# One broadcast product on VectorE becomes four products with a per-partition scalar

## What was changed

The one instruction that multiplies the 128x512 one-hot with t, broadcast along the free axis, becomes four `tensor_scalar` instructions, one for each chunk, which take t from one column as a per-partition scalar. The same products are written; the semaphore is raised by the last of the four.

```diff
                 dve.wait_ge(hot, g + 1)
                 dve.wait_ge(t_ready, g + 1)
-                dve.tensor_tensor(scores[:, 0, :, :], onehot[:, j % 4, :, :],
-                                  t_edge[:, j % 4, :, 0:1].to_broadcast([P, GROUP, P]), ALU.mult).then_inc(scored[0], 1)
+                for c in range(GROUP):
+                    last = dve.tensor_scalar(scores[:, 0, c, :], onehot[:, j % 4, c, :], t_edge[:, j % 4, c, 0:1], None,
+                                             ALU.mult)
+                last.then_inc(scored[0], 1)
                 yield
```

## The computation

```python
Wh = (x @ W_w + W_b).reshape(N, H, D)              # H = 2 heads, D = 128
s = jnp.einsum('nhd,d->nh', Wh, a_src)
t = jnp.einsum('nhd,d->nh', Wh, a_dst)
e = jax.nn.leaky_relu(s[src] + t[dst], negative_slope=0.2)
m = jax.ops.segment_max(e, src, num_segments=N)
ex = jnp.exp(e - m[src])
denom = jax.ops.segment_sum(ex, src, num_segments=N)
alpha = ex / denom[src]
agg = jax.ops.segment_sum(alpha[:, :, None] * Wh[dst], src, num_segments=N)
```

## Where the time went without the edit

| What | Value |
|---|---|
| median of three runs | 8464.31 us |
| the profiled execution, its own time | 8464.96 us |
| span of the profiled execution | 8463.2 us |
| busy, whole span: TensorE, VectorE, ScalarE, GpSimd | 5938.2, 5712.4, 2421.3, 5743.5 us |
| attention pass, stretch 1800 to 2600 us: TensorE, VectorE, ScalarE, GpSimd busy | 771.05, 675.84, 701.98, 618.14 us of 800 |
| the same stretch: granted TensorE clock, share of the DMA engines | 1.00, 0.37 |
| VectorE product of the first head (L1641), stretch 2200 to 3800 us | 299 instructions, 206.8 us, 692 ns each |
| ScalarE waiting for the powers from VectorE (ahead of L1537), same stretch | 162.3 us before 299 instructions |
| VectorE waiting for gathered rows (ahead of L1628), same stretch | 249.1 us before 299 instructions |

### Profiler output for the unedited kernel

How to read it: one execution, slowest core, us unless ns; L and a number is a source line. 1 busy time by engine, 2 the same in 40 slices (tenths; PEclk the granted TensorE clock), 3 DMA queues, 4 the chain that set the end, 5 groups by cost and what they waited for, 6 DMA issues and landing times. The chain is left out here.

```text
span 8463.2 us, 128148 instructions
## 1 busy us (share of the span) xinstructions
PE 5938.2 (70%) x26169; PEld 4124.4 (49%) x26169; DVE 5712.4 (67%) x19082; ACT 2421.3 (29%) x8424; POOL 5743.5 (68%) x5670
## 2 busy tenths in 40 slices
PE   4366656999999999996566666666675666666664
PEld 3244435666666666664444444444444444444443
DVE  3788974888888888888555555555545555555556
ACT  0000002888888888883000000000030000000002
POOL 0267764777777777770677777777727777777775
PEclk9755558999999999998777888777798888888887
DMA  0000004333333333336444444444363444444444
GB/s 19 11 3 2 2 2 142 100 99 99 99 99 99 99 99 99 99 99 226 118 117 119 117 118 118 117 118 117 114 208 116 118 118 117 118 117 118 117 118 135
DMA packets 446223, 861.32 MB, mean 102 GB/s; under 512 B 110729, under 2 KB 279090, under 8 KB 446085
## 3 DMA queue, kind: packets, MB, share of 16 engines
q0 software_dynamic: 263072, 684.51, 28.8%
q1 hardware_dynamic: 143374, 137.38, 5.3%
q10 hardware_dynamic: 39703, 38.59, 1.3%
HBM read 766.06 MB, written 94.02 MB: 102 GB/s over the span
## 5 line engine op out<-in xcount | busy, mean ns | idle before, releaser
L1407 POOL DMA_INDIRECT rows_s<-through,wanted_s x3328 | 3151.2, 947 | 1052.1 <-issue 1012.3
L1872 PE MATMUL part_s<-rows_s,onehot_s 128*128 128x257 f32 (+1 forms) x6656 | 2254.3, 497 | 1633.2 <-DMA rows_s<-through,wanted_s 1626.8
L1872 PEld LDWEIGHTS part_s<-rows_s,onehot_s 128*128 128x128 f32 x6656 | 1553.2, 244 | 2255.1 <-issue 1490.6
L1407 POOL DMA_INDIRECT rows<-table,wanted x1760 | 1819.4, 1034 | 546.3 <-issue 530.3
L1902 DVE SCALAR_TENSOR_TENSOR acc<-part_s,share,acc 128x256 f32 x1664 | 805.4, 484 | 854.4 <-PE part_s L1872 819.8
L1905 DVE TENSOR_TENSOR acc<-acc,part_s 128x257 f32 x1664 | 704.7, 424 | 963.1 <-PE part_s L1872 940.3
L1841 ACT ACTIVATE own_T_s<-side_T_s 128x256 f32<-128x256 f32 x196 | 75.3, 384 | 3931.5 <-PE side_T_s L1853 3542.8
L1542 ACT ACTIVATE weighted<-rows,weighted 128x128 f32<-128x128 f32 x3520 | 1076.2, 389 | 14.2
L1590 PE MATMUL part<-weighted,onehot_g 128*128 128x258 f32 x3520 | 1036.8, 422 | 0.2 <-ACT weighted L1542 0.2
L1889 DVE TENSOR_SCALAR onehot_s<-ramp,spot 128x128 f32<-128x128 f32 x3328 | 1023.8, 308 | 0.0
L703 POOL DMA_INDIRECT list<-moved_w,address_w x416 | 633.0, 1522 | 341.2 <-DVE moved_w L943 154.2
(11 more groups left out here) (286 smaller groups left out, 6598.4 us busy)
## 6 DMA issues: line engine op xcount, KB each, us to landing
rows_s<-through,wanted_s POOLq DMA_INDIRECT x3328, 2.7
rows<-table,wanted POOLq DMA_INDIRECT x1760, 2.8
own<-table SPq DMA_DIRECT2D x14, 896.0 KB, 9.2
x<-total ACTq DMA_DIRECT2D x14, 896.0 KB, 8.4
through<-through_e ACTq DMA_DIRECT2D x14, 896.0 KB, 4.1
own_in_s<-x SPq DMA_DIRECT2D x98, 128.0 KB
rest<-own_r_s ACTq DMA_DIRECT2D x98, 128.0 KB
rest_m<-rest SPq DMA_DIRECT2D x14, 896.0 KB, 7.0
```

The source lines that it names most:

```text
L1407: pool.indirect_dma_start(out=k.rows[:, at, 0:width], out_offset=None, in_=table[:, :], in_offset=bass.IndirectOffsetOnAxis(ap=k.wanted[:, ...
L1872: pe.matmul(part[:, c, 0:WIDE], onehot[:, j % 4, c, :], k.rows[:, r * GROUP + c, 0:WIDE], start=True, stop=True).then_inc(summed, 1)
```

## Measured

Faster: a run takes 1.8% less time than it did.

The changed kernel takes 8314.89 us (median of four runs, 8310.25 to 8316.59) against 8463.56 us for the kernel before in the same session. The ratio is 0.9824, 95% interval 0.9806 to 0.9841: 149 us faster.

What follows compares the result with a forecast made beforehand. The prediction took GpSimd's indirect DMAs in the attention pass as the bound: 8464 us less 153 us of gather stretch, plus 20 us given back by ScalarE, made about 8330 us, with a range of 8295 to 8420 us.

Steps and rivals of the forecast that it cites:

- GpSimd sets the pace of the attention pass: Attention pass: GpSimd's 1760 indirect DMAs take 1819.4 us plus 546.3 us of issue, 5.38 us for each of 440 groups.
- The term of 153 us: Attention-pass gathers: removing L1641 removes the stretch, (1034 - 947) ns x 1760 = 153 us, all on the path.
- just what one stretched gather in four gives: Attention-pass gathers: the mean of 1034 ns against 947 ns in later passes fits one stretched gather in four.
- VectorE's longer product would vanish in its waiting: VectorE in each attention group: four instructions add 0.15 to 0.2 us, absorbed by 0.88 us of waiting for gathered rows.
- The 20 us that ScalarE was to give back: ScalarE, busy 702 of 800 us, waits for powers that come 0.15 us later; some 20 us of the gain is lost.
- a VectorE instruction with two operands from SBUF keeps GpSimd waiting, and tensor_scalar does not: Gathers beside VectorE: the two-operand product at L1641 stretches one from 0.95 to 1.34 us; tensor_scalar would cause no stretch.
- the 512-element one-hot, with two operands, might slide onto the start of a gather: One-hot of L1635 in the attention pass: sliding onto a gather's start would lose most of the gain.

## Looking back

### Why the prediction was right, and which of its reasons was wrong

The main cause of the outcome: before, in nearly every one of the 440 groups one of GpSimd's four gathers was held up until VectorE's long product ended, by 0.35 us in the mean (0.95 us becoming 1.34 us in the group shown). The change removes nearly all of the hold, as it cuts the product into short pieces: the pass's gathers fell from 1819.4 to 1667.0 us, 152 us, and the kernel became 149 us faster (8463.56 to 8314.89 us). The predicted time of 8330 us, range 8295 to 8420, holds it.

- That GpSimd sets the pace of the attention pass was right. Its gathers and the time between them filled the pass before and after, and in four variants besides the change the kernel gained 88 to 133 us of gathering and 90 to 130 us of time.
- The term of 153 us, from a mean gather of 1034 ns against 947 ns in the other passes, was right: the mean is now 947 ns. (That the mean was "just what one stretched gather in four gives" holds only roughly: the shown gathers would give (3 x 0.95 + 1.34) / 4 = 1.05 us, as the shown one was among the longer.)
- That VectorE's longer product would vanish in its waiting was right. The product went from 0.69 to 0.88 us, and VectorE's wait for rows from 374.4 to 135.4 us.
- The 20 us that ScalarE was to give back was the term mis-sized: the gathers lost 152 us and the kernel 149, so at most some 4 us were given back. ScalarE's wait for powers shrank from 162.3 us for 299 groups to 105.6 us for 280, 0.54 to 0.38 us a group, so ScalarE still had room.
- The reason given for the hold was wrong in one half: "a VectorE instruction with two operands from SBUF keeps GpSimd waiting, and tensor_scalar does not". A single 128x512 tensor_scalar in its place (with the first chunk's t for all four) holds the gather as well (a gather of 1.12 us for 0.95, to the end of the product), and that kernel gained 90 us, not 149. And four 128x128 products that keep both operands gained 130 us. What counts is how long the one instruction has still to run at the moment 0.13 us into a gather, a value fitted to the trace and called the gather's step here. Cutting the product did most of it, 133 of the 152 us of gathering; the scalar form, faster by element, did the rest as far as the gathers show, though the two kernels' times have overlapping intervals. By the prediction's own reason the single tensor_scalar would have done as well. That the new form came in four short pieces counted in the prediction only as a cost to VectorE, and it was luck that the change had them. The passes that follow, with their 3328 tensor_scalars of 128x128 and gathers of 947 ns, had been read as evidence on the kind of operand, but they only showed that short ones do no visible harm.
- The prediction feared that the 512-element one-hot, with two operands, might slide onto the start of a gather and hold that instead. It stayed nearly harmless because of its place: in a stretch of 400 us it began 0.22 to 0.41 us after a gather's start, before and after the change. In the pass of the kernel before it covered a gather's step four times, and those four gathers were held to its end, the longest 1.26 us, so the fear was well founded. The same long product, only moved so that mostly 0.10 and not about 0.35 us of it were left at the gather's step, gained 107 us, which shows that place and remainder decide.

What stays open: that 0.13 us into a gather is where GpSimd first reads or writes SBUF is inferred from the fit; no run shows what it does there. And once the one-hot is four instructions, VectorE halts for some 3 to 4 us in each turn of its loop of eight groups. Every such halt has 8 KB transfers of an "instruction" DMA queue inside it (306 packets in that kernel, 46 in the kernel before), so VectorE probably waits for instructions; that, and whether the longer loop or the addresses from registers bring it about, is not shown.

### What to carry to other kernels

Where GpSimd's indirect DMAs set the pace, compare their mean duration between passes: a group of equal gathers with a longer mean hides a few that were held, and the timeline shows under which VectorE instruction. Cut that instruction into short ones, or move it, so that little of it is left when a gather begins; changing the kind of operand alone is not the cure. Then look at the next engine: with the one-hot cut as well the gathers stayed short (955 ns in the mean), and the kernel was 24 us slower than the one before, with 146 us of halts in VectorE. Where a cut adds instructions to a loop, compare the packets of the "instruction" queues before and after (46 against 307 there).

### What the hardware showed that was not expected

- A VectorE instruction does not hold GpSimd over its whole span in the trace. Of four back-to-back 128x128 products of 0.29 us, 0.21 us apart, the second held a gather only from 0.37 to 0.50 us after the first one's start, its last 0.13 us; gathers whose step (0.13 us after their start) came at 0.29 to 0.36 us were not held. The Trainium skill (SBUF — State Buffer, "Who interferes with whom") has the shared ports taken for the whole instruction; for the 128x512 product the gathers do last until its end, but its beginning does not hold either: where the product had started at most 0.17 us before a gather's step, the gather took 0.95 us (5 of 435 in the kernel before, 14 of 432 with the product moved). The border is not sharp, as the one-hot of the changed kernel did hold two gathers from steps 0.14 and 0.15 us after its start. For the short ones the measurement decides: about half of the profiled span.
- A tensor_scalar of 128x512 in fp32 took 487 ns and a tensor_tensor 692 ns, while at 128x128 they were nearly alike (283 and 289 ns). The fixed part of the faster one is larger: extrapolated to no elements, an estimate, 283 - 128 x 0.53 = 215 ns against 289 - 128 x 1.05 = 155 ns.
- Three small instructions more in a group (four in place of one), with their scalars at addresses from a register, came with a halt of VectorE of 3 to 4 us in every turn of eight groups, and with about five transfers of 8 KB a turn on an "instruction" DMA queue; three more with fixed addresses came with neither.
